# Reordered opening, edge, degree and mask stages, a third edge table, bias rows by DMA, and a first aggregation by node tile, in a four-block graph network

**Profile.** One profiled execution on the slowest core, in us unless ns is written; L12 is line 12 of the kernel. 1 busy time (PEld: TensorE's weight loads), 2 busy tenths in 40 slices (PEclk: granted clock), 3 DMA queues, 4 the chain that ended last, 5 costly groups with the idle time before them and its releaser, 6 DMA issues.

```text
span 665.2 us, 9527 instructions
## 1 busy us (share of the span) xinstructions
PE 615.6 (93%) x3519; PEld 575.7 (87%) x3519; DVE 436.5 (66%) x811; ACT 271.2 (41%) x464; POOL 195.9 (29%) x181
## 2 busy tenths in 40 slices
PE   1859999999997998999999799899979999999996
PEld 1759999999997988888899799888859999988885
DVE  5799996667676864998887844653288433346245
ACT  3413335333334344887623444342235433434102
POOL 4086656665104994434200000500000000031004
PEclk9979999999998999999999799899989999999998
DMA  9864555666972570000073034453400344372102
GB/s 285 235 144 97 118 121 119 133 134 170 246 176 79 106 116 2 1 1 2 1 158 96 1 82 115 142 190 117 128 0 1 99 125 129 126 240 100 70 0 96
DMA packets 104620, 71.55 MB, mean 108 GB/s; under 512 B 45882, under 2 KB 98725, under 8 KB 104321
## 3 DMA queue, kind: packets, MB, share of 16 engines
q1 hardware_dynamic: 96512, 63.82, 35.1%
q0 software_dynamic: 8064, 7.16, 6.1%
HBM read 65.77 MB, written 5.19 MB: 107 GB/s over the span
## 4 chain that ended last, share of the span: by engine, by line
PE 79%; DVE 8%; POOL 6%; ACT 2%; DMA 2%; SPq 2%; issue 1%; DVEq 0%; POOLq 0%; ACTq 0%
PE ps L1080 24%; PE ps L1082 23%; PE ps L1081 23%; PE ps L1258 3%; PE ps L1180 3%; POOL tmp L463 2%; DMA raw<-in_L_gnn_wq_dram 2%; POOL tmp L464 1%; DVE stats L731 1%; DVE x_sb L1004 1%; PE ps L1119 1%; POOL tmp L461 1%; PE ps L1095 1%; SPq L301 1%; POOL tmp L465 1%
## 5 line engine op out<-in xcount | busy, mean ns | idle before, releaser
L1080 PE MATMUL ps<-a_hi,ring_hi 128*128 128x384 f32 (+1 forms) x352 | 120.5, 342 | 2.3 <-DVE ring_lo L725 2.3
L1082 PE MATMUL ps<-a_lo,ring_hi 128*128 128x384 f32 (+1 forms) x352 | 119.5, 339 | 0.0
L1081 PE MATMUL ps<-a_hi,ring_lo 128*128 128x384 f32 (+1 forms) x352 | 119.4, 339 | 0.0
L725 DVE TENSOR_TENSOR ring_lo<-raw,ring_hi 128x1024 fp32r<-128x1024 f32 (+2 forms) x56 | 71.2, 1293 | 53.5 <-ACT ring_hi L502 53.5
L417 POOL TENSOR_TENSOR x_sb<-x_sb,mask 128x1024 f32<-128x1024 f32 x9 | 23.4, 2628 | 215.2 <-DMA mask<-in_L_gnn_b_dram 192.3
L438 POOL DMA_INDIRECT cells<-rows,place x48 | 74.7, 1556 | 39.5 <-DMA cells<-rows,place 29.0
L502 ACT ACTIVATE ring_hi<-raw 128x1024 fp32r<-128x1024 f32 (+2 forms) x56 | 57.4, 1046 | 57.5 <-PE ps L1082 57.4
L507 ACT ACTIVATE ring_hi<-ps 128x1024 fp32r<-128x1024 f32 x56 | 57.2, 1021 | 36.4 <-DVE ps L718 25.1
L718 DVE STREAM_TRANSPOSE ps<-raw 128x1024 f32<-128x1024 f32 x56 | 70.0, 1252 | 2.4 <-DMA raw<-in_L_gnn_wq_dram 1.2
L727 DVE TENSOR_TENSOR ring_lo<-ps,ring_hi 128x1024 fp32r<-128x1024 f32 x56 | 67.4, 1203 | 4.2 <-ACT ring_hi L507 4.1
L1080 PEld LDWEIGHTS ps<-a_hi,ring_hi 128*128 128x128 f32 (+1 forms) x352 | 67.5, 192 | 2.8 <-DVE ring_lo L725 2.6
(11 more groups left out here) (210 smaller groups left out, 1314.0 us busy)
## 6 DMA issues: line engine op xcount, KB each, us to landing
raw<-in_L_gnn_W_dram SPq DMA_DIRECT2D x22, 512.0 KB, 3.7
raw<-in_L_gnn_W_self_dram SPq DMA_DIRECT2D x16, 512.0 KB, 4.7
raw<-in_L_gnn_W_neigh_dram SPq DMA_DIRECT2D x16, 512.0 KB, 4.4
raw<-in_L_gnn_wq_dram SPq DMA_DIRECT2D x32, 128.0 KB, 6.0
raw<-in_L_gnn_wiq_dram SPq DMA_DIRECT2D x32, 128.0 KB, 2.8
raw<-in_L_gnn_wk_dram SPq DMA_DIRECT2D x32, 128.0 KB, 2.6
raw<-in_L_gnn_wik_dram SPq DMA_DIRECT2D x32, 128.0 KB, 3.0
raw<-in_L_gnn_wv_dram SPq DMA_DIRECT2D x32, 128.0 KB, 4.4
```

The costliest lines, as they stand in the source:

```text
L725: eng.tensor_tensor(d, r, as32(h), ALU.subtract).then_inc(w_lo, 1)
L1080: eng.matmul(out_, l[0], r[0], start=first, stop=False)
L1081: eng.matmul(out_, l[1], r[0], start=False, stop=False)
L1082: return eng.matmul(out_, l[0], r[1], start=False, stop=last)
```

**Timings so far.**

- time, median of 3: 665.82 us (665.59 to 667.53)
- profiled execution: 667.06 us, its span 665.2 us
- mean granted clock of TensorE: 0.972

**Computes.**

```python
h = relu(layernorm(x))                       # block 0: attention, 16 heads
q = h @ wq.T + bq; k = h @ wk.T + bk; v = h @ wv.T + bv
q2 = q @ wiq.T + biq; k2 = k @ wik.T + bik; v2 = v @ wiv.T + biv   # split into heads
mask[src, dst] = softplus(edge_type_weights)[edge_type - 1]        # -inf elsewhere; diagonal w[3] if empty
x = x + softmax(q2 @ k2.T / 8 + mask) @ v2 @ wo.T + bo
h = relu(layernorm(x))                       # block 1: two GCN layers, 1024 -> 1500 -> 1024
isd = rsqrt(in_degree + 1)                   # edges and self loops
agg(y) = segment_sum(y[src] * isd[src] * isd[dst], dst)
x = x + agg(relu(agg(h @ W1) + b1) @ W2) + b2
h = relu(layernorm(x))                       # block 2: two SAGE layers, mean over in-edges
h1 = relu(h @ Wself0 + mean(h) @ Wneigh0 + sb0)
x = x + h1 @ Wself1 + mean(h1) @ Wneigh1 + sb1
h = relu(layernorm(x))                       # block 3
W = zeros(1024, 1024).at[src, dst].add(edge_weight)
x = x + h @ W.T + b3
```

**Modification.**

- Opening: bias loads move from SyncE's queue to ScalarE's, blanking of the tables waits for weight loads, and the first transposes use five PSUM banks instead of three, with the low parts of the first three blocks ahead of the first weight unit's.
- Edges: each edge step moves one weight unit later on TensorE and VectorE; three tables instead of two.
- Bias rows of bo, b2 and sb1 are added to x by accumulating DMAs that GpSimd issues, instead of by GpSimd itself.
- The mask's diagonal term moves behind the edge chains on GpSimd.
- Cells, degrees and their roots move into the layer before (wv, L == 4); the degrees as rows are six transposes of the column form.
- First aggregation: node tile by node tile into eight banks; then the first two W1 units together, feature block by feature block; the edge weights are turned after them.

Of the diff, the parts that the prediction speaks of:

```diff
@@ -41,7 +41,7 @@
...
-    CHAINS = 2
+    CHAINS = 3
...
@@ -179,10 +179,11 @@
...
+        FIRST_BANKS = (4, 5, 0, 1, 2, 3, 6, 7)
...
-        TURN_BANKS = ((6, 7, 5), (5, 3, 7))
-        NORM_ACT = (2, 1, 2, NT)
+        TURN_BANKS = ((6, 7, 5, 2, 3), (5, 3, 7))
+        NORM_ACT = (2, 2, 2, NT)
...
@@ -309,23 +313,9 @@
...
-            eng.wait_ge(consts, 1)
-            for name, v in (("q", bq), ("iq", biq), ("k", bk), ("ik", bik), ("v", bv), ("iv", biv), ("s0", sb0)):
-                row = bias_rows[ROWS[name]:ROWS[name] + KT, :]
...
             for s in range(2, SLOTS):
                 load_turned(0, s, s)
             eng.dma_start(sp[:, 0, :], etw.partition_broadcast(P)).then_inc(etw_in, 16)
-            eng.wait_ge(ids_flat, 1)
-            eng.dma_start(brow, bo.partition_broadcast(P)).then_inc(brow_in, 16)
...
@@ -361,20 +351,16 @@
...
-                    eng.dma_start(brow, b2.partition_broadcast(P)).then_inc(brow_in, 16)
+                    eng.dma_start(brow, b3.partition_broadcast(P)).then_inc(brow_in, 16)
...
-            eng.wait_ge(xb_ready, 2 * NT)
-            eng.dma_start(brow, sb1.partition_broadcast(P)).then_inc(brow_in, 16)
...
-            eng.wait_ge(xb_ready, 3 * NT)
-            eng.dma_start(brow, b3.partition_broadcast(P)).then_inc(brow_in, 16)
...
@@ -401,6 +387,7 @@
...
             for c in range(CHAINS):
+                eng.wait_ge(landed[1 if c == 0 else 3], 16 * QUADS)
                 eng.dma_start(cells[c][:, :].rearrange("(p r) a -> p (r a)", p=P), as32(blank)).then_inc(blanked[c], 16)
...
@@ -410,23 +397,15 @@
...
-            def add_row(n):
-                eng.wait_ge(brow_in, 16 * (n + 1))
+            def add_row(n, row):
                 for t in range(NT):
                     wait_normed(eng, n, t)
-                    eng.tensor_tensor(x_sb[:, t, :], x_sb[:, t, :], brow, ALU.add).then_inc(xb_ready, 1)
-
-            add_row(0)
+                    eng.dma_start(x_sb[:, t, :], row.partition_broadcast(P), accum_op=ALU.add).then_inc(xb_added, 16)
...
             eng.tensor_tensor(sp[:, 1, :], sp[:, 3, :], sp[:, 1, :], ALU.subtract).then_inc(soft_step, 1)
-            eng.wait_ge(xb_ready, NT)
-            for t in range(NT):
-                away = mask[:, t, :]
-                link(eng.tensor_scalar(away, iota[:, :], -float(t * P), part[:, 0:1], ALU.add, ALU.is_equal))
...
@@ -448,6 +427,14 @@
                         eng.wait_ge(cells_read[t], 16 * c)
                         eng.dma_start(cells_in[t], tables[c][t], accum_op=ALU.add).then_inc(cells_read[t], 16)
 
+            add_row(0, bo)
+
+            eng.wait_ge(ids_flat, 1)
+            for t in range(NT):
+                away = mask[:, t, :]
+                link(eng.tensor_scalar(away, iota[:, :], -float(t * P), part[:, 0:1], ALU.add, ALU.is_equal))
+                link(eng.tensor_scalar(away, away, -1.0, -FAR, ALU.add, ALU.mult))
...
@@ -527,14 +531,28 @@
...
+            eng.wait_ge(consts, 1)
+            for name, v in (("q", bq), ("iq", biq), ("k", bk), ("ik", bik), ("v", bv), ("iv", biv), ("s0", sb0)):
+                row = bias_rows[ROWS[name]:ROWS[name] + KT, :]
...
+
             norms(0)
+            turn_hi(0, range(0, 3), a_t)
             hi_of_unit(0, 0)
-            turn_hi(0, KT, a_t)
+            turn_hi(0, range(3, KT), a_t)
             hi_of_unit(1, 1)
...
@@ -604,16 +632,19 @@
...
-                if L == 5:
-                    for t in range(NT):
...
+                elif L == 4:
+                    for o in range(KT):
+                        u = L * KT + o
+                        hi_of_unit(u + 2, (u + 2) % SLOTS)
+                        turned_out(L, u, o, o % SLOTS)
+                        if o < NT:
+                            take_cells(o)
+                        if o == 6:
+                            isd_roots()
...
@@ -774,9 +813,11 @@
...
             flip(0, 0, 16 * QUADS)
+            turn_lo(0, range(0, 3), a_t)
             lo_of_unit(0, 0)
+            turn_lo(0, range(3, KT), a_t)
+            eng.wait_ge(t_lo, 5)
             flip(1, 1, 16 * QUADS)
-            turn_lo(0, KT, a_t)
             lo_of_unit(1, 1)
             flip(2, 2, 16 * QUADS)
...
@@ -825,19 +866,16 @@
 
             def degrees():
                 eng.wait_ge(deg_up, 1)
-                dcol = ps[:, 7, N:N + 2 * NT].rearrange("p (t a) -> p t a", a=2)[:, :, 0]
-                eng.wait_ge(consts, CONSTS)
-                drow = ps[:, 7, 0:N]
-                link(eng.tensor_scalar(row_isd[:, :], drow, 1.0, None, ALU.add))
+                dcol = ps[:, 7, 0:2 * NT].rearrange("p (t a) -> p t a", a=2)[:, :, 0]
                 link(eng.tensor_scalar(col_isd[:, 0:NT], dcol, 1.0, None, ALU.add))
-                eng.reciprocal(row_isd[:, :], row_isd[:, :])
                 eng.reciprocal(col_isd[:, 0:NT], col_isd[:, 0:NT]).then_inc(isd_sq, 1)
-                link(eng.tensor_scalar(row_inv[:, :], drow, 1.0, None, ALU.max))
                 link(eng.tensor_scalar(col_inv[:, 0:NT], dcol, 1.0, None, ALU.max))
-                eng.reciprocal(row_inv[:, :], row_inv[:, :])
                 eng.reciprocal(col_inv[:, 0:NT], col_inv[:, 0:NT]).then_inc(deg_read, 1)
-                eng.wait_ge(deg_read, 1)
-
+
+            def kinds(t):
+                eng.wait_ge(cells_read[t], 16 * CHAINS)
+                kind = cells_in[t].rearrange("p (m a) -> p m a", a=CELL)[:, :, 0].bitcast(I32)
+                eng.tensor_scalar(kind, kind, (ETYPES - 1) << 23, None, ALU.bitwise_and).then_inc(kind_up, 1)
 
             def turned_out(L, u, o, s):
                 eng.wait_ge(acc_hi, u + 1)
@@ -900,10 +932,20 @@
...
                         if u == 0:
                             codes()
+                        if 2 <= u < U_DUPS + 2:
+                            fill_rows(u - 2)
                         if 1 <= u <= U_DUPS:
-                            fill_rows(u - 1)
-                        if u < U_DUPS:
-                            find_same(u)
+                            find_same(u - 1)
...
+                        if o < NT:
+                            kinds(o)
+                        if o == 5:
+                            degrees()
...
@@ -939,17 +981,18 @@
...
                                     variance(t, NT * HALF + i * NT + t + 1, PAIRS)
-                                    if t == 1:
-                                        eng.wait_ge(deg_ready, 2)
-                                        coefs(1, 0, col_isd)
-                                        norm_tile(1, 1, col_isd)
+                                    if t < NT - 1:
+                                        eng.wait_ge(deg_ready, 1)
+                                        coefs(1, t, col_isd)
+                                    if t:
+                                        first_tile_lo(t - 1, b_n)
             norm_tile(1, 2, col_isd)
...
@@ -974,12 +1018,16 @@
...
-            norms_lo(1, b_n)
+            first_tile_lo(NT - 1, b_n)
+            eng.wait_ge(deg_rows, 2)
             aggregated_lo(0, row_isd, a_t)
-            turned_wedge()
+            lo_of_unit(U_W1 + 2, 2)
             for o in range(MT):
                 relu_lo(o, o, m_t, P if o < MT - 1 else LASTM)
-                lo_of_unit(U_W1 + o + 2, (o + 2) % SLOTS)
+                if o < MT - 1:
+                    lo_of_unit(U_W1 + o + 3, (o + 3) % SLOTS)
+                if o == 2:
+                    turned_wedge()
...
@@ -1087,12 +1135,12 @@
...
                 for k in range(tiles):
-                    if k >= 3:
-                        eng.wait_ge(t_lo, n + k - 2)
+                    if k >= len(banks):
+                        eng.wait_ge(t_lo, n + k - len(banks) + 1)
                     for t in range(NT):
                         if k == 0:
...
@@ -1130,13 +1176,20 @@
 
             def degrees():
                 eng.wait_ge(adj_raw, NT)
-                for s in range(NT):
-                    eng.matmul(ps[:, 7, 0:N], ones[:, :], adj[:, s, :], start=s == 0, stop=s == NT - 1)
                 for t in range(NT):
                     for s in range(NT):
-                        mm = eng.matmul(ps[:, 7, N + 2 * t:N + 2 * t + 2], adj[:, s, t * P:(t + 1) * P], ones[:, 0:2],
-                                        start=s == 0, stop=s == NT - 1)
+                        mm = eng.matmul(ps[:, 7, 2 * t:2 * t + 2], adj[:, s, t * P:(t + 1) * P],
+                                        ones[:, 0:2], start=s == 0, stop=s == NT - 1)
                 mm.then_inc(deg_up, 1)
+
+            def degree_rows():
+                eng.wait_ge(deg_ready, 1)
+                eng.wait_ge(deg_read, 1)
+                for j, col in enumerate((col_isd, col_inv)):
+                    for t in range(NT):
+                        tr = eng.transpose(ps[:, 6 + j, t * P:(t + 1) * P], col[:, t:t + 1].to_broadcast([P, P]),
+                                           ident[:, :])
+                tr.then_inc(deg_rows_up, 1)
 
             def turn_wedge():
```

(127 more changed lines are left out.)

56 lines of the change are left out of this document (24 added, 32 removed).

**Predicted.** TensorE was taken to bound the kernel, busy 615.6 of 665.2 us. Terms of 8.9 + 3 + 5.8 + 3 + 5 = 25.7 us, less 1.5 for moved gaps, took 665.8 to 641.6 us, range 634 to 651.

**Outcome.** Change in run time: -2.9%.

The changed kernel takes 647.64 us (median of 4 runs, 643.51 to 650.64); the kernel before took 666.67 us beside it (4 runs, 665.59 to 667.78). The ratio is 0.9712, 95% interval 0.968 to 0.9745: 19 us less. The runs of the changed kernel scatter by 7 us, those of the one before by 2 us.

The account below looks back on a forecast made before the run.

Parts of the forecast that it names:

- Second weight unit: TensorE's 7.4 us wait for the first key comparison, behind VectorE's edge codes: all 7.4 us back, plus 1.5 us of half clock.
- opening: At the start, transposes wait 3.1 us for banks; five banks instead of three take this away, about 3 us.
- Degrees: TensorE's wait for the adjacency copy and the slow clock after it: cells ready a layer earlier save 3.8 + 2 us.
- mask: VectorE waits 5.6 us for the mask; an earlier mask closes a short TensorE gap and its half clock: 3 us.
- First aggregation: TensorE's 4.4 us wait for the last low half, then 0.50 clock: starting on tile 0 early saves 5 of about 7 us.
- the strongest way to the other side: Third table's 1.7 MB and accumulating DMAs delay weights and cells; fourth layer stalls 30 us, about 672 us; slower: chance 0.03.

**Why the prediction was right, and what it missed.**

The forecast was 641.6 us with a range of 634 to 651; 647.64 us was measured. The direction was right, and so was the mechanism of most gains. The single largest cause of the gain is that GpSimd no longer adds bias rows to x while VectorE works: with that part of the change alone the kernel went from 666.23 to 655.44 us, 10.8 us, where the whole change won 19. The second is the first aggregation by node tile, which overlaps the normalisation.

- Second weight unit and opening, forecast 8.9 + 3 = 11.9 us. Measured 9.4 us, and up to 12.0 us in other profiled kernels with the same opening. The 7.4 us wait of TensorE for the edge codes went, above all because VectorE's copies fell from 2.30 to 0.23 us each once GpSimd's adds on x were gone. The prediction gave the credit to the DMAs and to the new order of the edge steps, without a split. With the bias rows by DMA alone, in the old order, the first unit of wiq (the second turned weight) already started at 62.7 us instead of 71.0, and with the whole change at 61.6 (59.0 to 61.6 in the profiled kernels that share this opening). So the order, the five banks and the moved bias loads together gave 1 to 4 us. Five banks did remove their 3.1 us wait, but TensorE then came to the edge ids 2.8 us too early, and ran at half clock behind that wait (0.50 granted from 28 to 30 us). This is a gap that moved and did not close; the sum took off 1.5 us for such gaps.
- Degrees and mask, forecast 5.8 + 3 = 8.8 us. The stretch from the first pair of wiv to the first attention product is 5.1 us shorter. In the stretch ahead of it the 3.8 us wait for the adjacency copy is gone too. Together that is 8.9 us, so these two terms fit, though no run takes them apart.
- First aggregation, forecast 5 us of about 7. The stretch from wo to the GCN's end is 9.3 us shorter, 3.7 of that with the bias rows by DMA alone, so 5.6 us are left for the aggregation and what moved beside it. With it held back until all three tiles are normalised the kernel takes 7.8 us more, so the overlap is real.
- Left out of the sum: GpSimd's add of b2, near the end of the GCN's first weight, had stretched a low part on VectorE from 1.23 to 3.39 us. That gave the 3.7 us just named. The prediction saw the same effect in the opening and did not ask where else GpSimd adds.
- The step that failed is the price of the strongest way to the other side. The prediction named it rightly, weights delayed by the third table and by accumulating DMAs, but as an unlikely stall of 30 us in the fourth layer (wik); the sum took nothing off for it. It came in the layer of wv, at 9.3 us: nine table reads of 0.6 MB and three bias adds of 0.5 MB filled the DMA engines from 135 to 180 us, and TensorE waited 6.3 us for a weight unit and ran at half clock after it. Without the third read-back (which leaves a third of the edges out) the time was 639.33 us, with only the adds of bo moved behind the mask work 641.89 us, and with both 638.08 us and no gap.

Taken together, the stretches gained 9.4 + 3.2 + 5.1 + 9.3 + 0.9 = 27.9 us against a forecast of 25.7, where 3.2 us is what the second stretch wins without the starving; less 9.3 us of starved weights this gives 18.6 us, the difference of the two spans. That the time fell inside the range is partly luck: the 3.7 us that the sum left out made up for part of the 9.3 us that it did not price, and without them the time would have been about 651.3 us. With the starving load out, the stretch from wiq to wiv would be 139.0 us against 142.2 before; with it, 148.3. So three tables, earlier degrees, earlier mask and the adds of bo where they were issued, all as built, lost 6.1 us in one stretch and won 5.1 us in the next: nothing, on balance. The fastest of these kernels that sums all edges is the one with the adds of bo behind the mask work, at 641.89 us.

What is not settled: how much the accumulating form of the reads costs. No run replaced them by plain reads, and reading three tables plainly needs more of SBUF and an add on an engine. Nor did any run keep two tables with the rest of the change, so what the third table itself is worth stays open; and the five banks, the moved bias loads and the new order of the edge steps were never run one by one.

**What to carry to other kernels.**

Look for short VectorE instructions that take ten times their length (2.30 us for 0.23 here), and see what GpSimd does at that time: an elementwise add on the idle engine can cost the critical one more than it saves. When work is moved from an engine to DMA, place it in the DMA share of the slices, not only off the engine's row; the kernel before had such a full stretch too, with two tables to read and TensorE busy throughout, and what was added to it starved the weights. A wait that is closed on a busy engine lets it run into the next one, so follow the chain one wait further before counting it: here 3.1 us for banks became 2.8 us for edge ids.

**What the runs showed of the hardware.**

While GpSimd added bias rows to x in SBUF, VectorE's instructions with both inputs in SBUF waited for whole GpSimd instructions: 2.25 us for a 128x48 tensor subtraction (0.21 in the changed kernel, where GpSimd is idle then), 3.39 us for the 128x1024 low part (1.23 without). So did casts of 128x48, which have one input: 2.3 us instead of 0.23. The low parts of the kernel before, by where their first input lies (view of the tile `ring_lo`):

```profile
L727 DVE TENSOR_TENSOR ring_lo<-ps,ring_hi x56: 1191/1200/1225, 14.6 to 350.6; 128x1024 fp32r<-128x1024 f32 x56
L725 DVE TENSOR_TENSOR ring_lo<-raw,ring_hi x56: 910/1226/3391, 357.2 to 627.5; 128x1024 fp32r<-128x1024 f32 x54, 128x736 fp32r<-128x736 f32 x1, 92x1024 fp32r<-92x1024 f32 x1
```

With one input in PSUM (`ps`) it never took more than 1.225 us. None of those stood beside an add on x, but this one stood beside an add of GpSimd to the mask (timeline of the kernel before):

```profile
221.18 1.20 DVE L727 TENSOR_TENSOR ring_lo<-ps,ring_hi 128x1024 fp32r<-128x1024 f32 x1
...
221.58 1.03 POOL L466 TENSOR_TENSOR mask<-mask,tmp 128x384 f32<-128x384 f32 x1
```

The Trainium skill, page "SBUF — State Buffer", section "Who interferes with whom", says that a VectorE instruction with two SBUF inputs contends with a GpSimd instruction that reads SBUF, and one with a single SBUF input, outside the two-port modes, does not. By that rule, the trace agrees for GpSimd's tensor adds (3391 ns beside one, at most 1225 ns with an input in PSUM). It does not for GpSimd's operations with a scalar. In the kernel with the bias rows by DMA alone, one of those ran from 29.82 to 31.43 us, and three 128x48 instructions of VectorE with two SBUF inputs, at 29.85, 30.50 and 31.13 us, took 0.21 us each beside it:

```profile
29.82 1.61 POOL L420 TENSOR_SCALAR mask<-iota,part 128x384 f32<-128x384 f32 x1
...
30.50 0.21 DVE L791 TENSOR_TENSOR wedge<-wedge 128x48 f32<-128x48 f32 x1
```

For two-port modes, which casts can enter, the page has the blocked engine wait for the whole instruction of the other. By that rule, the trace agrees: the 2.3 us of the small casts are as long as the adds of GpSimd beside them (6.95 us for three, 2.3 us each).

The DMA engines moved less when the reads accumulated. Windows of the kernel before; the first begins while the plain reads of the first table land (the first accumulating read is issued at 167.0 us), the second has accumulating reads of the second table only:

```profile
165.00:170.00 5.00, 5.00 (x30) 5.00 (x30) 2.98 (x4) 1.84 (x3) 1.77 (x2) 1.00 1.05 313
170.00:175.00 5.00, 5.00 (x31) 5.00 (x30) 3.21 (x4) 2.34 (x4) 1.33 (x3) 1.00 1.12 224
```

At a full share, 313 GB/s became 224, and weights are loaded in both; no run isolated this. In the changed kernel the full stretch moved 267 GB/s from 135 to 140 us and 221 to 232 GB/s from there to 180 us. An add of one 512 KB bias row there took 11.7 to 16.9 us to land (4.9 to 8.6 us for the six later ones), though GpSimd's queue issued it and the weights come from SyncE's. The Trainium skill, page "DMA: Bandwidth & Descriptors", section "Issuing engines are not separate DMA queues", says that DMAs from different engines run on the same 16 DMA engines and interleave. By that rule, the runs agree: moving three DMAs that GpSimd issues took VectorE's wait for weights that SyncE issues from 13.4 to 6.0 us.
